# Attention on one core: the transposes of a head's probabilities, two head slots or three behind its scores

## The chip, the cores and the metric

The kernel runs on 1 of the 8 cores of a Trainium2 chip. The metric is the device time of one execution in microseconds (us); the median of three runs of the kernel before is 3332.74 us.

## What is computed

The input is one sequence of 1024 rows with 256 features. Four layers are added to it in turn: a state space layer, a block of attention and mixture of experts, an attention layer, and the same block again. So attention is computed three times, and only that is touched. Its core, cut from the reference (32 query heads, 8 key and value heads, head width 64, so each key head serves a group of 4 query heads):

```python
q = (h @ wq).reshape(B, S, NHEADS, HEAD_DIM)
k = (h @ wk).reshape(B, S, KVHEADS, HEAD_DIM)
v = (h @ wv).reshape(B, S, KVHEADS, HEAD_DIM)
q, k = _rope(q, k)
...
scores = jnp.einsum('bqhd,bkhd->bhqk', q, k) / np.float32(np.sqrt(HEAD_DIM))
scores = jnp.where(causal[None, None], scores, jnp.float32(-1e+30))
attn = jax.nn.softmax(scores, -1)
o = jnp.einsum('bhqk,bkhd->bqhd', attn, v).reshape(B, S, NHEADS * HEAD_DIM)
x = x + o @ wo
```

## The kernel before

`attention` (L236) is written once and called three times. Each engine has a program of its own, ordered by hand, and engines meet by semaphores that count up. Work is cut into 64 tiles: a tile `n` is one of 8 key heads (`group(n)`) and one block of 128 query rows (`tile(n)`, 0 to 7). Since the mask is causal, tile index t needs keys only up to (t + 1) * 128, so its scores are 128 to 1024 wide. The list `GROUP_TILE` mixes wide and narrow tiles: after a start of 0, 1, 2, 3 the indices go 4, 5, 0, 6, 1, 7, 2, 3 over and over. A tile has four query heads `h`, and `step(n, it)` handles one tile in four slots, one per head, on each engine. `spans` (L323) writes the first tiles out, runs the middle as a loop of 16 tiles and writes the last ones out.

What a head goes through, with the lines:

- PE: scores of head (n, h) into one of two pairs of PSUM banks (L375), and a matmul that adds the causal mask (L378).
- DVE: the negative maximum of each row, `nmax` (L537).
- ACT: `prob` = exp(scores + nmax), with row sums (L477). This is done in the next slot. There are two `prob` buffers in turn.
- PE: `prob` is transposed in blocks of 128 columns (L363) into PSUM banks 4 and 5. This is done two slots after the scores (`two_back`, L344). A head of five blocks or more uses both banks, in two chunks; a head of up to four blocks uses bank 4 if `h` is even and bank 5 if it is odd.
- ACT copies the transposed blocks to `pT_hi` in a rounded form (L467, second chunk L471), and DVE subtracts that from the bank to get the rest, `pT_lo` (L526, second chunk L532). After the subtraction the bank is free for the next transpose (`plo_done`, L360).
- PE multiplies `pT_hi` and `pT_lo` of all four heads with v (L443, L446): the first half in the fourth slot of the tile after, the second half in the first slot of the tile behind that one.

Before the transpose PE waits for the exp of that head (`exp_done`, L356) and for the bank. The scores of slot s write into the banks that the exp of slot s - 2 has read; since PE has waited for that exp just before, for the transpose, the scores have no wait of their own.

Each slot has further work for tiles ahead or behind. In the first slot PE projects q, k and v for tile n + 2 (L391) and DVE rotates them and splits v (L546 to L555) and normalises the output of tile n - 2 (L567). In the second slot PE transposes q (L401), ACT copies it (L483) and the rounded output (L490), and POOL takes the rest of the output (L595). In the third slot PE transposes k (L407) and the reciprocal row sums (L417), and ACT copies both (L503, L509). In the fourth slot PE does the output projection (L431) in twelve matmuls. In every slot ACT's order is: hi of two slots back, exp of one slot back, the further copies; DVE's order is: lo of two slots back, maximum of this slot, the further work.

Of the kernel before, what the change touches and what calls it, by code (L numbers as in the profile page):

```python
# [20 lines left out]
ACT = mybir.ActivationFunctionType  # L21
AX = mybir.AxisListType

P = 128
L = 1024
# [5 lines left out]
G = HQ // HKV  # L31
# [24 lines left out]
class Core:  # L56
# [16 lines left out]
    def sb(self, name, shape, dt=F32, ctx=None):  # L73
        return (ctx or self.ctx).enter_context(self.nc.sbuf_tensor(name, shape, dt))
# [8 lines left out]
    def count(self, sem, n, loop=None):  # L83


        if loop is None:
            assert n >= 1
            return self.before[sem] + n
        return loop[0] * loop[1] + (self.before[sem] + n)
# [146 lines left out]
def attention(c, h_parts, w, acc):  # L236
# [12 lines left out]
    s_of = lambda h: banks[:, 2 * (h % 2):2 * (h % 2) + 2, :].rearrange("p b n -> p (b n)")  # L249
# [15 lines left out]
    with ExitStack() as ctx:  # L265
        ph = c.phase
        c.phase += 1
        sb = lambda name, shape, dt=F32: c.sb(f"{name}{ph}", shape, dt, ctx)
# [4 lines left out]
        qT = [sb(f"qT{i}", [P, G, P], F32R) for i in range(2)]  # L273
        kT = [sb(f"kT{i}", [P, 2, L], F32R) for i in range(2)]
        vv = [sb(f"v{i}", [P, NT, 3, HD], F32R) for i in range(2)]
        prob = [sb(f"prob{i}", [P, L]) for i in range(2)]

        pT_hi, pT_lo = ([sb(f"pT_{x}{i}", [P, NT, G, P], F32R) for i in range(2)] for x in ("hi", "lo"))
        nmax = sb("nmax", [P, 4])
# [8 lines left out]
        def real(n, it):  # L288
            return it is not None or 0 <= n < STEPS

        def at(sem, n, j=1, it=None):

            k = per_step[sem]
            return count(sem, k * n + j, None if it is None else (it, k * BODY))
# [45 lines left out]
        def turned(b, tiles):  # L340

            return pt[b][:, 0:tiles * P].rearrange("p (j n) -> p j n", j=tiles)

        def two_back(n, h):  # L344
            return (n, h - 2) if h >= 2 else (n - 1, h + 2)

        with nc.Block() as block:
            @block.tensor
            def _(pe):
                def step(n, it):  # L350
                    for h in range(G):
                        n2, h2 = two_back(n, h)
                        i2 = (4 * n2 + h2) % 2

                        if real(n2, it):
                            pe.wait_ge(exp_done, at(exp_done, n2, h2 + 1, it))  # L356
                            for chunk, (bank, first, blocks) in enumerate(chunks(n2, h2)):
                                user = last_user(n2, h2, bank)
                                if user:
                                    pe.wait_ge(plo_done, at_lo(*user, it))  # L360
                                for j in range(blocks):
                                    jj = first + j
                                    ins = pe.transpose(pt[bank][:, j * P:(j + 1) * P],  # L363
                                                       prob[i2][:, jj * P:(jj + 1) * P], c.ident[:, :])
                                ins.then_inc(t1_done if chunk else t0_done, 1)
                        if real(n, it):
                            t, par = tile(n), group(n) % 2
                            if h == 0:
                                pe.wait_ge(qt_evac, at(qt_evac, n, 1, it))
                                pe.wait_ge(kt_evac, at(kt_evac, n, 1, it))  # L370
                            s_ps, width = s_of(h), (t + 1) * P
                            for lo in range(0, width, 512):
                                hi = min(lo + 512, width)
                                for part in range(2):
                                    pe.matmul(s_ps[:, lo:hi], qT[n % 2][:, h, :], kT[par][:, part, lo:hi],  # L375
                                              start=part == 0, stop=part == 1 and hi < width)

                            pe.matmul(s_ps[:, width - P:width], c.ident16[:, :], c.causal16[:, :],  # L378
                                      start=False, stop=True).then_inc(s_done, 1)
# [73 lines left out]
            @block.scalar  # L453
            def _(a):
                for part in range(2):
                    a.wait_ge(w.loaded[part], count(w.loaded[part], 16))
                    a.activation(w.parts[part][0][0][:, :, :], w.raw[part][:, :, :], ACT.Copy).then_inc(w.hi_done[part], 1)

                def step(n, it):
                    for h in range(G):  # L460
                        n2, h2 = two_back(n, h)
                        if real(n2, it):
                            a.wait_ge(t0_done, at(t0_done, n2, h2 + 1, it))
                            if h2 == 0 and real(n2 - 2, it):
                                a.wait_ge(pv_done, at(pv_done, n2 - 2, 1, it))
                            bank, _, tiles = chunks(n2, h2)[0]
                            a.activation(pT_hi[n2 % 2][:, 0:tiles, h2, :], turned(bank, tiles), ACT.Copy).then_inc(phi0_done, 1)  # L467
                            if tile(n2) >= 4:
                                bank, first, tiles = chunks(n2, h2)[1]
                                a.wait_ge(t1_done, at_late(t1_done, n2, h2, it))  # L470
                                a.activation(pT_hi[n2 % 2][:, first:first + tiles, h2, :], turned(bank, tiles),  # L471
                                             ACT.Copy).then_inc(phi1_done, 1)
                        n1, h1 = (n, h - 1) if h else (n - 1, 3)
                        if real(n1, it):
                            width = (tile(n1) + 1) * P
                            a.wait_ge(max_done, at(max_done, n1, h1 + 1, it))
                            a.activation(prob[h1 % 2][:, 0:width], s_of(h1)[:, 0:width], ACT.Exp,  # L477
                                         bias=nmax[:, h1:h1 + 1], scale=1.0,
                                         accum_out=sums[:, n1 % 2, h1:h1 + 1]).then_inc(exp_done, 1)
                        if h == 1 and real(n + 1, it):  # L480
                            a.wait_ge(qt_done, at(qt_done, n + 1, 1, it))

                            a.activation(qT[(n + 1) % 2][:, :, :].rearrange("p h n -> p (h n)"),  # L483
                                         shared, ACT.Copy, scale=float(HD) ** -0.5).then_inc(qt_evac, 1)
                        if h == 1 and real(n - 2, it):
                            m = n - 2
                            a.wait_ge(norm_done, at(norm_done, m, 1, it))
                            if real(m - 1, it):
                                a.wait_ge(op_done, at(op_done, m - 1, 1, it))
                            a.activation(oT_parts[0][:, :, :], oT[:, :, :], ACT.Copy).then_inc(ohi_done, 1)  # L490
                        if h == 3:
                            for part, t, freed in ((0, 2, proj_done), (1, 5, op_done)):
                                g = split_group(n, t, it)
                                if g is not None:
                                    if g >= 2 or it is not None:
                                        a.wait_ge(freed, at(freed, 8 * g - 7, 1, it))
                                    a.wait_ge(w.loaded[part], w.at(w.loaded[part], g, 16, it))
                                    a.activation(w.parts[part][g % 2][0][:, :, :], w.raw[part][:, :, :],
                                                 ACT.Copy).then_inc(w.hi_done[part], 1)
                        if h == 2 and real(n + 1, it):  # L500
                            m = n + 1
                            a.wait_ge(kt_done, at(kt_done, m, 1, it))
                            a.activation(kT[group(m) % 2][:, :, tile(m) * P:(tile(m) + 1) * P],  # L503
                                         shared[:, 0:2 * P].rearrange("p (a n) -> p a n", a=2), ACT.Copy).then_inc(kt_evac, 1)
                        if h == 2 and real(n - 1, it):
                            a.wait_ge(rt_done, at(rt_done, n - 1, 1, it))
                            if real(n - 2, it):
                                a.wait_ge(norm_done, at(norm_done, n - 2, 1, it))
                            a.activation(rec_rows[:, :], rec_ps, ACT.Copy).then_inc(rt_evac, 1)  # L509
                spans(a, step)  # L510

            @block.vector
            def _(v):
# [3 lines left out]

                def step(n, it):
                    for h in range(G):
                        n2, h2 = two_back(n, h)  # L520
                        if real(n2, it):
                            if h2 == 0 and real(n2 - 2, it):
                                v.wait_ge(pv_done, at(pv_done, n2 - 2, 1, it))
# [1127 lines left out]
```

## Time and profile before

| | |
|---|---|
| runs | 3327.60, 3332.74, 3348.33 us; median 3332.74 |
| profiled execution | span 3345.9 us from its first to its last instruction; the page gives no time of its own beside it |
| instructions | 56200, of these 18450 matmuls |
| busy | PE 2988.4, DVE 2210.2, ACT 1765.1, POOL 1241.3 us |

PE is the matmul engine, PEld its weight loads (they overlap matmuls), DVE, ACT and POOL the vector, scalar and general engines, SP the one that issues transfers. Idle time stands with the instruction that it precedes, and behind it the instruction of another engine that ended it, as far as semaphore events show. Idle time before an engine that is not the bound costs nothing. Ends of matmuls are modelled, since they are pipelined.

### The profile page before, as it was taken

The numbers are of one execution on the slowest core, as the hardware profiler recorded it, in microseconds if no ns is written. First come the engines' busy times: TensorE is split into PE (matmuls) and PEld (weight loads), VectorE is DVE, ScalarE is ACT, GpSimd is POOL, SyncE is SP. The second block draws the span as 40 slices with busy tenths as digits, with TensorE's granted clock in tenths as the row PEclk, the third lists the DMA queues.
The fourth block names the chain that finished last, engine by engine and source line by source line (L and its number), as shares of the span: only waits on it lengthen the run. The fifth ranks groups of instructions, "written<-read, shape, count | busy, mean of one in ns | idle before, by whom it ended". The sixth has DMA issues, their size and how long they took to land. (4 is left out here: it accounts for less than half of the span.)

```text
span 3345.9 us, 56200 instructions
## 1 busy us (share of the span) xinstructions
PE 2988.4 (89%) x18450; PEld 2468.2 (74%) x18450; DVE 2210.2 (66%) x4564; ACT 1765.1 (53%) x3989; POOL 1241.3 (37%) x1399
## 2 busy tenths in 40 slices
PE   5799689999999889979999999977999999997998
PEld 3466477777777778867777777766777777776887
DVE  5554467676777656666767777766767767774666
ACT  3222166666666533326666666655656656663333
POOL 1565344344444212224444344324344444431221
PEclk9676599999999989979999999997999999997999
DMA  1000000000000011100000000000000000001110
GB/s 45 1 1 0 29 12 12 13 6 13 12 7 1 5 53 47 47 29 12 12 13 12 7 12 7 1 18 17 12 13 12 8 13 12 1 1 38 48 47 32
DMA packets 16243, 57.07 MB, mean 17 GB/s; under 512 B 2016, under 2 KB 4960, under 8 KB 15968
## 3 DMA queue, kind: packets, MB, share of 16 engines
q1 hardware_dynamic: 15968, 53.59, 4.8%
q8 instruction: 150, 2.46, 0.3%
q14 instruction: 125, 1.02, 0.1%
HBM read 52.54 MB, written 1.05 MB: 16 GB/s over the span
## 5 line engine op out<-in xcount | busy, mean ns | idle before, releaser
L467 ACT ACTIVATE pT_hi<-banks 128x384 fp32r<-128x384 f32 (+3 forms) x768 | 360.5, 469 | 762.4 <-PE banks L363 760.4
L595 POOL TENSOR_TENSOR oT_lo<-oT,oT_hi 128x512 fp32r<-128x512 f32 x192 | 245.7, 1280 | 1283.7 <-ACT oT_hi L490 1283.7
L526 DVE TENSOR_TENSOR pT_lo<-banks,pT_hi 128x384 fp32r<-128x384 f32 (+3 forms) x768 | 401.4, 523 | 473.3 <-ACT pT_hi L467 467.7
L363 PE MATMUL banks<-ident,prob 128*128 128x128 f32 x3456 | 528.2, 280 | 136.7 <-ACT prob L477 84.7
L375 PE MATMUL banks<-kT,qT 128*128 128x512 f32 (+3 forms) x2304 | 606.6, 372 | 1.7 <-ACT kT L503 1.7
L363 PEld LDWEIGHTS banks<-ident,prob 128*128 128x128 f32 x3456 | 393.2, 141 | 281.0 <-DVE pT_lo L526 84.9
L537 DVE TENSOR_REDUCE nmax<-banks 128x1 f32<-128x768 f32 (+7 forms) x768 | 574.5, 748 | 25.2 <-PE banks L378 20.8
L477 ACT ACTIVATE prob<-banks,nmax 128x768 f32<-128x768 f32 (+7 forms) x768 | 573.6, 747 | 3.9 <-DVE nmax L537 3.9
L375 PEld LDWEIGHTS banks<-kT,qT 128*128 128x128 f32 x2304 | 384.0, 194 | 40.3 <-issue 2.8
L443 PE MATMUL banks<-pT_hi,v 128*128 128x512 f32 x864 | 342.5, 396 | 0.3 <-ACT rec_rows L509 0.2
L446 PE MATMUL banks<-pT_lo,v 128*128 128x512 f32 x864 | 341.7, 395 | 0.0
L903 POOL TENSOR_TENSOR w_lo<-w_raw,w_hi 128x1536 fp32r<-128x1536 f32 x30 | 105.2, 3507 | 406.5 <-ACT w_hi L833 406.5
L431 PE MATMUL banks<-wo_hi,oT_hi 128*128 128x256 f32 x768 | 233.2, 304 | 16.0 <-POOL oT_lo L595 16.0
L532 DVE TENSOR_TENSOR pT_lo<-banks,pT_hi 128x384 fp32r<-128x384 f32 (+1 forms) x384 | 236.9, 617 | 0.3
L431 PE MATMUL banks<-wo_hi,oT_lo 128*128 128x256 f32 x768 | 217.7, 284 | 0.0
L431 PE MATMUL banks<-wo_lo,oT_hi 128*128 128x256 f32 x768 | 217.2, 283 | 0.0
L808 PE MATMUL banks<-h_hi,w_hi 128*128 128x512 f32 x512 | 202.4, 395 | 13.8 <-PEq L658 13.8
L471 ACT ACTIVATE pT_hi<-banks 128x384 fp32r<-128x384 f32 (+1 forms) x384 | 210.0, 547 | 0.0
L808 PE MATMUL banks<-h_lo,w_hi 128*128 128x512 f32 x512 | 201.9, 394 | 0.0
L808 PE MATMUL banks<-h_hi,w_lo 128*128 128x512 f32 x512 | 200.9, 392 | 0.0
L847 ACT ACTIVATE hid_hi<-hid 128x512 fp32r<-128x512 f32 x128 | 81.0, 632 | 197.0 <-DVE hid L868 197.0
L567 DVE TENSOR_TENSOR oT<-banks,rec_rows 128x512 f32<-128x512 f32 x192 | 132.0, 687 | 77.3 <-PE banks L446 71.0
(195 smaller groups left out, 6689.8 us busy)
## 6 DMA issues: line engine op xcount, KB each, us to landing
w_raw<-in_experts SPq DMA_DIRECT2D x32, 768.0 KB, 4.3
wo_raw<-in_ffn_wo SPq DMA_DIRECT2D x16, 512.0 KB, 3.3
wqkv_raw<-in_ffn_wqkv SPq DMA_DIRECT2D x16, 384.0 KB, 3.1
wo_raw<-in_attn_wo SPq DMA_DIRECT2D x8, 512.0 KB, 3.3
wqkv_raw<-in_attn_wqkv SPq DMA_DIRECT2D x8, 384.0 KB, 3.1
mb_w_in<-in_w_in SPq DMA_DIRECT2D x1, 1344.0 KB, 7.7
x_res<-in_x SPq DMA_DIRECT2D x1, 1024.0 KB, 5.4
rope<-in_ffn_rope SPq DMA_DIRECT2D x2, 512.0 KB, 3.8
```

What stands on the lines that cost most here:

```text
L363: ins = pe.transpose(pt[bank][:, j * P:(j + 1) * P], prob[i2][:, jj * P:(jj + 1) * P], c.ident[:, :])
L375: pe.matmul(s_ps[:, lo:hi], qT[n % 2][:, h, :], kT[par][:, part, lo:hi], start=part == 0, stop=part == 1 and hi < width)
L431: ins = pe.matmul(shared[:, 0:D], oT_parts[op][:, q, :], wo[group(m) % 2][wp][:, q, :], start=i == 0, stop=i == 3 * G - 1)
L443: pe.matmul(o_ps, V[:, j, 1:3, :].rearrange("p a d -> p (a d)"), pT_hi[m % 2][:, j, :, :].rearrange("p h n -> p (h n)"), start=j == 0, sto ...
L446: ins = pe.matmul(o_ps, V[:, j, 0:2, :].rearrange("p a d -> p (a d)"), pT_lo[m % 2][:, j, :, :].rearrange("p h n -> p (h n)"), start=False ...
L467: a.activation(pT_hi[n2 % 2][:, 0:tiles, h2, :], turned(bank, tiles), ACT.Copy).then_inc(phi0_done, 1)
L477: a.activation(prob[h1 % 2][:, 0:width], s_of(h1)[:, 0:width], ACT.Exp, bias=nmax[:, h1:h1 + 1], scale=1.0, accum_out=sums[:, n1 % 2, h1:h ...
L526: v.tensor_tensor(pT_lo[n2 % 2][:, 0:tiles, h2, :], turned(bank, tiles), pT_hi[n2 % 2][:, 0:tiles, h2, :].bitcast(F32), ALU.subtract).then ...
L532: v.tensor_tensor(pT_lo[n2 % 2][:, first:first + tiles, h2, :], turned(bank, tiles), pT_hi[n2 % 2][:, first:first + tiles, h2, :].bitcast( ...
L537: v.tensor_reduce(nmax[:, h:h + 1], s_of(h)[:, 0:(tile(n) + 1) * P], AX.X, ALU.max, negate=True).then_inc(max_done, 1)
L595: g.tensor_tensor(oT_parts[1][:, :, :], oT[:, :, :], oT_parts[0][:, :, :].bitcast(F32), ALU.subtract).then_inc(olo_done, 1)
L808: ins = pe.matmul(banks[:, 2 * (unit % 2) + mat, :], W[wp][:, mat, k, m * P:(m + 1) * P], H[hp][:, k, s * 512:(s + 1) * 512], start=n == 0 ...
```

## The change

The transposes of a head's probabilities, with the hi copies and lo subtractions that follow them, are done three slots behind the scores in place of two, on PE, ACT and DVE alike. There are four probability buffers, one per head of a tile. The scores get a wait of their own for the exp of two slots before, which frees their banks.

```diff
-        prob = [sb(f"prob{i}", [P, L]) for i in range(2)]
+        prob = [sb(f"prob{i}", [P, L]) for i in range(G)]
...
-        def two_back(n, h):
-            return (n, h - 2) if h >= 2 else (n - 1, h + 2)
+        def earlier(n, h, k):
+            return (n, h - k) if h >= k else (n - 1, h + G - k)
+
+        LAG = 3
...
-                        n2, h2 = two_back(n, h)
-                        i2 = (4 * n2 + h2) % 2
-
+                        n2, h2 = earlier(n, h, LAG)
...
-                                                       prob[i2][:, jj * P:(jj + 1) * P], c.ident[:, :])
+                                                       prob[h2][:, jj * P:(jj + 1) * P], c.ident[:, :])
...
+                            n3, h3 = earlier(n, h, 2)
+                            if real(n3, it):
+                                pe.wait_ge(exp_done, at(exp_done, n3, h3 + 1, it))
                             s_ps, width = s_of(h), (t + 1) * P
...
-                            a.activation(prob[h1 % 2][:, 0:width], s_of(h1)[:, 0:width], ACT.Exp,
+                            a.activation(prob[h1][:, 0:width], s_of(h1)[:, 0:width], ACT.Exp,
...
-                        n2, h2 = two_back(n, h)
+                        n2, h2 = earlier(n, h, LAG)
```

The two lines at the end stand in the programs of ACT and DVE. In the changed kernel L363 keeps its number, and what stands behind it moves three lines down (L375 is L378 there, and so on).

How instructions move, at three places in the loop. Names carry a buffer number and then the 2 of the first attention call: prob32 is buffer 3; a semaphore in brackets is what the instruction waits for (at_exp the exp, at_plo the lo subtraction). First PE in the third slot of the 1024-wide tile, before:

```order
L356 REGISTER_ALU
L360 REGISTER_ALU [waits at_exp]
L363 MATMUL banks<-ident,prob02 128x128 [waits at_plo]
L363 MATMUL banks<-ident,prob02 128x128 x3
L360 REGISTER_ALU
L363 MATMUL banks<-ident,prob02 128x128 [waits at_plo]
L363 MATMUL banks<-ident,prob02 128x128 x3
L375 MATMUL banks<-kT02,qT12 128x512 x4
L378 MATMUL banks<-causal16,ident16 128x128
```

And the same slot in the changed kernel:

```order
L360 REGISTER_ALU [waits at_exp]
L363 MATMUL banks<-ident,prob32 128x128 [waits at_plo]
L363 MATMUL banks<-ident,prob32 128x128
L373 REGISTER_ALU
L378 MATMUL banks<-kT02,qT12 128x512 [waits at_exp]
L378 MATMUL banks<-kT02,qT12 128x512 x3
L381 MATMUL banks<-causal16,ident16 128x128
```

The transposes are now those of the last head of the tile before, two blocks in place of eight; a register operation and a wait for exp stand between them and the scores. Next ACT in the same tile, from the first exp to the second, before:

```order
L477 ACTIVATE prob02,sums2<-banks,nmax2 128x1024 [waits at_max]
L481 REGISTER_ALU
L483 ACTIVATE qT02<-banks 128x512 [waits at_qt]
L490 ACTIVATE oT_hi2<-oT2 128x512 [waits at_op,at_norm]
L467 ACTIVATE pT_hi12<-banks 128x4x128 [waits at_pv,at_t0]
L470 REGISTER_ALU
L471 ACTIVATE pT_hi12<-banks 128x4x128 [waits at_t1]
L476 REGISTER_ALU
L477 ACTIVATE prob12,sums2<-banks,nmax2 128x1024 [waits at_max]
```

And in the changed kernel:

```order
L480 ACTIVATE prob02,sums2<-banks,nmax2 128x1024 [waits at_max]
L484 REGISTER_ALU
L486 ACTIVATE qT02<-banks 128x512 [waits at_qt]
L493 ACTIVATE oT_hi2<-oT2 128x512 [waits at_op,at_norm]
L470 ACTIVATE pT_hi02<-banks 128x2x128 [waits at_t0]
L479 REGISTER_ALU
L480 ACTIVATE prob12,sums2<-banks,nmax2 128x1024 [waits at_max]
```

Between the two exps ACT copied the eight blocks of its own tile's first head, and now copies the two blocks of the narrow tile before. In the 384-wide tile that follows, the same stretch of ACT, before:

```order
L477 ACTIVATE prob02,sums2<-banks,nmax2 128x384 [waits at_max]
L481 REGISTER_ALU
L483 ACTIVATE qT12<-banks 128x512 [waits at_qt]
L490 ACTIVATE oT_hi2<-oT2 128x512 [waits at_op,at_norm]
L467 ACTIVATE pT_hi02<-banks 128x3x128 [waits at_pv,at_t0]
L476 REGISTER_ALU
L477 ACTIVATE prob12,sums2<-banks,nmax2 128x384 [waits at_max]
```

And in the changed kernel:

```order
L480 ACTIVATE prob02,sums2<-banks,nmax2 128x384 [waits at_max]
L484 REGISTER_ALU
L486 ACTIVATE qT12<-banks 128x512 [waits at_qt]
L493 ACTIVATE oT_hi2<-oT2 128x512 [waits at_op,at_norm]
L470 ACTIVATE pT_hi12<-banks 128x4x128 [waits at_t0]
L474 ACTIVATE pT_hi12<-banks 128x4x128 [waits at_t1]
L479 REGISTER_ALU
L480 ACTIVATE prob12,sums2<-banks,nmax2 128x384 [waits at_max]
```

Here the stretch gets the eight blocks of the wide tile before, where it had three of its own.

## Rows read from the trace of the kernel before

**Rows 1.** The page: the span, its first part, and the granted clock in 40 slices

```profile
span 3345.9 us, 56200 instructions
...
PE 2988.4 (89%) x18450; PEld 2468.2 (74%) x18450; DVE 2210.2 (66%) x4564; ACT 1765.1 (53%) x3989; POOL 1241.3 (37%) x1399
...
PEclk9676599999999989979999999997999999997999
```

**Rows 2.** Waits, whole span: engine, line <- releaser: us in total, times, longest

```profile
ACT pT_hi L467 <- PE banks L363: 760.4, 390, 5.6
...
PE banks L363 <- ACT prob L477: 84.7, 241, 0.8
...
PEld banks L378 <- issue: 82.9, 384, 0.3
...
PE banks L363 <- DVE pT_lo L526: 32.1, 83, 0.6
...
PE banks L363 <- issue: 16.7, 6, 3.7
```

**Rows 3.** Timeline of PE, 730 to 822 us: start, duration, instruction [idle before <- releaser]

```profile
735.98 0.76 PE L363 MATMUL banks<-ident,prob 128*128 128x128 f32 x5 [0.39 <-ACT prob L477]
738.42 0.76 PE L363 MATMUL banks<-ident,prob 128*128 128x128 f32 x5 [0.31 <-ACT prob L477]
...
747.69 0.87 PE L363 MATMUL banks<-ident,prob 128*128 128x128 f32 x6 [0.33 <-ACT prob L477]
750.34 0.87 PE L363 MATMUL banks<-ident,prob 128*128 128x128 f32 x6 [0.35 <-ACT prob L477]
...
759.46 0.33 PE L363 MATMUL banks<-ident,prob 128*128 128x128 f32 x1 [0.36 <-ACT prob L477]
760.98 0.32 PE L363 MATMUL banks<-ident,prob 128*128 128x128 f32 x1 [0.23 <-DVE pT_lo L526]
...
772.92 0.98 PE L363 MATMUL banks<-ident,prob 128*128 128x128 f32 x7 [0.51 <-ACT prob L477]
...
779.25 0.98 PE L363 MATMUL banks<-ident,prob 128*128 128x128 f32 x7 [0.33 <-ACT prob L477]
...
781.86 0.44 PE L363 MATMUL banks<-ident,prob 128*128 128x128 f32 x2 [0.41 <-DVE pT_lo L526]
...
793.18 1.09 PE L363 MATMUL banks<-ident,prob 128*128 128x128 f32 x8 [0.20 <-ACT prob L477]
796.34 1.09 PE L363 MATMUL banks<-ident,prob 128*128 128x128 f32 x8 [0.40 <-ACT prob L477]
...
805.71 0.55 PE L363 MATMUL banks<-ident,prob 128*128 128x128 f32 x3 [0.54 <-DVE pT_lo L526]
...
817.30 0.65 PE L363 MATMUL banks<-ident,prob 128*128 128x128 f32 x4 [0.35 <-ACT prob L477]
819.46 0.65 PE L363 MATMUL banks<-ident,prob 128*128 128x128 f32 x4 [0.31 <-DVE pT_lo L526]
```

**Rows 4.** Timeline of ACT and DVE in the 1024-wide tile, 794 to 796 us

```profile
794.04 0.59 ACT L467 ACTIVATE pT_hi<-banks 128x512 fp32r<-128x512 f32 x1
794.51 0.60 ACT L471 ACTIVATE pT_hi<-banks 128x512 fp32r<-128x512 f32 x1
...
795.34 0.68 DVE L532 TENSOR_TENSOR pT_lo<-banks,pT_hi 128x512 fp32r<-128x512 f32 x1
...
795.99 0.22 ACT L477 ACTIVATION_READ_ACCUMULATOR prob<-banks,nmax 128x1 f32 x1
```

**Rows 5.** Timeline of the second slots of the 128-, 256- and 384-wide tiles

```profile
759.11 0.55 DVE L532 TENSOR_TENSOR pT_lo<-banks,pT_hi 128x384 fp32r<-128x384 f32 x1
...
780.80 0.66 PE L401 MATMUL banks<-ident,qk_parts 128*128 128x128 f32 x4 [0.26 <-DVE v L555]
...
781.73 0.68 DVE L532 TENSOR_TENSOR pT_lo<-banks,pT_hi 128x512 fp32r<-128x512 f32 x1
...
805.57 0.68 DVE L532 TENSOR_TENSOR pT_lo<-banks,pT_hi 128x512 fp32r<-128x512 f32 x1
```

More of the change, by code:

```diff
@@ L519, in step @@
                     for h in range(G):
-                        n2, h2 = two_back(n, h)
+                        n2, h2 = earlier(n, h, LAG)
                         if real(n2, it):
```

## The prediction

> I call a head of a tile a slot (four per tile of 128 queries, 256 per attention call, three calls). T is the transpose of a head's probabilities on PE, hi the copy of it to pT_hi on ACT, lo the subtraction on DVE that ends the use of the PSUM bank, exp the activation that makes prob.
>
> **What bounds the kernel now.** First the page: PE is busy 89% of the span and no other engine comes near [rows 1]. The granted clock reads 9 of 10 throughout the three attention calls, except in the slices in which one begins or ends: near the upper of its two levels, 2.4 GHz, so what is left to gain there is idle time. So next the list of waits, kept to PE. Before T (L363) it stood still 84.7 us for exp, 32.1 us for lo and 16.7 us for "issue" [rows 2]. The last one is six gaps of up to 3.7 us, where PE itself is late and which no lag touches. The 84.7 + 32.1 = 116.8 us are what the change can reach, 3.5% of the span. ACT in turn waited 760.4 us for T [rows 2], but an engine that waits for the bound one costs nothing by that.
>
> Then the timeline of T in one period of the order of tiles, tile indices 4, 5, 0, 6, 1, 7, 2, 3 (92 us, from 730 to 822). All its waits are 14 [rows 3]: T of 5 blocks 0.39 + 0.31, of 6 blocks 0.33 + 0.35, of 1 block 0.36 + 0.23, of 7 blocks 0.51 and then 0.33, of 2 blocks 0.41, of 8 blocks 0.20 + 0.40, of 3 blocks 0.54, of 4 blocks 0.35 + 0.31. The sum is 5.02 us. The reader is to see that they stand in the third and fourth slot of a tile (0.33 apart, which stands in the second), never in the first.
>
> Why there: look at ACT in the 1024-wide tile [rows 4]. Its hi copies at 794.04 and 794.51 come behind two more copies that ACT owes in the second slot, so exp follows them and its accumulator read ends at 795.99 + 0.22 = 796.21. T starts at 796.34, 0.13 later: it waited for exp. The lo it needs had ended at 795.34 + 0.68 = 796.02. In the narrow tiles DVE is late instead: in the 2-block case T starts at 781.86, while DVE is still to end the second lo at 781.73 + 0.68 = 782.41 [rows 3, 5]. A "lo" label is not always lo: the 4-block T at 819.46 is that of an odd head in a narrow tile, which by the code uses the second bank, last used two heads before, so its 0.31 can only be exp's.
>
> **The change part by part.**
>
> *Removed: T's wait for the exp of the slot before.* T of slot s-3 needs an exp that ended more than a slot ago. What is late next is lo, at the same place of DVE's order as before, or the arrival of PE itself. Tile by tile of the period, from [rows 3, 4, 5]:
>
> - 5, 7 and 8 blocks' tiles: lo is in time. In the 1024-wide tile PE would have arrived at 796.34 - 0.40 - 0.20 = 795.74; T's first four blocks take 4 x 0.11 us and the second chunk needs lo at 796.02 + 0.05, which is met. Saved: 0.70 + 0.51 + 0.60 = 1.81. ACT is relieved there too: ahead of the second exp it now copies two blocks of the tile before, not eight of its own.
> - 6 and 4 blocks' tiles: 0.68 + 0.66 = 1.34, less some 0.2 that I allow for a lo or an exp that is then late by a tenth. Saved: 1.14.
> - 1 block's tile: the third slot's T is now that of the wide tile before, two chunks of 3 blocks. PE comes at 759.46 - 0.36 = 759.10; the second chunk needs the lo that ends at 759.11 + 0.55 = 759.66 (about 759.71 at PE). Total wait 0.28 in place of 0.36, and the 0.23 goes, since PE comes 5 blocks later. Saved: 0.31.
> - 2 blocks' tile: the 0.33 is not saved, since the next thing, the transposes of q (L401), already waits 0.26 for DVE's v [rows 5] and would wait 0.59. T then needs both lo of the wide tile: 0.41, three blocks of work (0.33), then until 782.41 + 0.05: 0.27 more. Saved: -0.27.
> - 3 blocks' tile: same pattern, 0.54, four blocks (0.44), then until 805.57 + 0.68 + 0.06 = 806.31, 0.16 more. Saved: -0.16.
>
> Sum: 1.81 + 1.14 + 0.31 - 0.27 - 0.16 = 2.83 of 5.02 us, 56%. Of 116.8 us that is 65.9 us.
>
> *Moved: hi and lo, one slot later on ACT and DVE, with their T.* The number is the same, as is their place in a slot. Only at the borders between wide and narrow tiles does a slot get another width, which the list above has counted. What is queued behind hi on ACT is exp and the copies of q, k and the reciprocal rows; behind lo on DVE the max. In a narrow tile the second exp comes some 0.7 us later (two wide hi ahead of it), and the scores that need it stand behind T, scores, k and rec transposes on PE, about 2 us of work. PV in the fourth slot needs the last lo of the tile before, now made one slot before it and no longer two; the output projection (twelve matmuls) stands in front of it on PE. Cost 0.
>
> *Added: a wait of the scores for exp(s-2).* The same exp was awaited by T ahead of them, so it ends at the same time, and now T lies in front as cover: 0.32 to 1.09 us [rows 3], against waits of at most 0.51. I take 0 for waiting (the 0.2 above holds the exceptions). For handling: 254 waits per call, 762 in all; the register operations per slot stay as many, one of them moves from ahead of T to ahead of the scores. From below: T of 5 blocks (0.76) has a register operation and a second wait in its middle, that of 4 blocks (0.65) has not, and the step of 0.11 is that of 5 to 6, 6 to 7 and 7 to 8 blocks (0.87, 0.98, 1.09) [rows 3]. So a satisfied wait costs under 0.01 us. From above: the nearest gap that isn't a wait for anyone is the weight load before the causal matmul, 82.9 us in 384 times, 0.216 us each [rows 2]: 165 us. I take 0, the row that has the same kind of wait on the same engine.
>
> *Added: two probability buffers* (8 KB per partition): no instruction, no transfer. *Fill and drain:* the last head of each call is transposed one slot later, where PE waited anyway; I allow 0 to 2 us per call, 2 us in all.
>
> The sum: 65.9 - 2 = 64 us, 1.9%. The profiled execution has a span of 3345.9 us [rows 1], 2.4 us under the slowest of the three runs (3348.33) and 13.2 above their median. Its span would be 3282. The gain is made of small waits that repeat in every run, so I take it from the median: 3332.7 - 64 = **3269 us**.
>
> **The rivals.**
>
> *A. As worked out*: 3269 us, from 3240 (all of the waits but the lo ones of the narrow tiles, with luck 93 us) to 3299 (half of the sum).
>
> *B. All waits go.* ACT and DVE have slack over a whole tile, and PE, once a slot ahead, might never meet them. 116.8 us: 3216 us. Against it: the lo in narrow tiles follow work that PE's own first slot hands to DVE, so DVE starts no earlier.
>
> *C. The wait changes its place only.* If in the second and third slot ACT, not PE, sets the pace, then PE just waits at the scores or at lo. For it: ACT runs back to back there [rows 4]. Against it: ACT stands idle before the tile's other slots, 760.4 us in all. 0 to 20 us are saved: 3323 us.
>
> *D. The added wait is paid in full, slower.* The scores can't be prepared behind T while a register operation and a wait stand between them: at each of 762 places PE runs dry for a moment. At 0.08 us each the gain is eaten (64 / 762), from 0.13 us it is over 1% slower; at 0.216 us the time is 3269 + 165 = 3434 us. Against it the step of 0.11 us.
>
> The Trainium skill (Advanced Engine Details and Errata, Network/Comms) states 50 to 100 ns for reading a semaphore's value from a sequencer. If each of the 762 were paid like that, an estimate by that page is 38 to 76 us more, 3307 to 3345 us; by the row of this trace it is nothing. A wait that is already met inside T shows no such cost, so the trace speaks against using that figure here.
>
> *E. The lag doesn't come about.* The order of the changed kernel shows prob buffers 0 to 3 in turn and the second exp wait at the scores, so hardly: 3333 us.
>
> **How the numbers follow.** A 0.65, B 0.10, C 0.15, D 0.08, E 0.02. One per cent (33 us) is about what a measurement of this kernel tells from no change. Faster by more: nearly all of A and B, 0.74. Within: a hundredth of A, C, E and 0.03 of D, 0.21. Slower: the rest of D, 0.05. The range from 3230 to 3325 us holds A, half of B, half of C and a little of D, eight in ten. The price of D's upper bound lies outside, at under 5%.
>
> **What would show it.** Right: T's waits for exp near 0 and those for lo still 30 to 55 us, in the third slot of the tiles that are 128, 256 and 384 wide; no wait over 10 us at the scores; the transposes of q waiting for DVE some 8 us longer than now (24 periods of 0.33); PE's busy time unchanged. C shows as new idle time before the scores (the line that is L375 now). D shows as "issue" or PE-queue idle before the scores, some 0.1 us in every slot. It is wrong in its main step if lo waits grow by what exp waits lose.

## The result and the profile after

The changed kernel takes 3231.35 us (median of 4 runs, 3226.36 to 3249.72) against 3330.17 us before (4 runs, 3327.53 to 3348.33). The ratio is 0.9695, 95% interval 0.9655 to 0.9736, so 3.05% or 102 us were saved. Forecast were 64 us, and the time lies at the low end of the range.

The page of the changed kernel, its span, first part and granted clock, answers to [rows 1]:

```profile
span 3232.5 us, 56299 instructions
...
PE 2952.9 (91%) x18450; PEld 2465.8 (76%) x18450; DVE 2202.1 (68%) x4564; ACT 1761.1 (54%) x3989; POOL 1241.9 (38%) x1399
...
PEclk8676699999999989988999999997999999998999
```

Between the two profiled executions lie 3345.9 - 3232.5 = 113.4 us, more than the ratio says. A part of that isn't the change's. The view of one line gives its first and last start. Before, the first projection and the last accumulation of attention:

```profile
L391 PE MATMUL banks<-wqkv_hi,h_hi x384: 334/419/689, 406.2 to 2981.1; 128*128 128x384 f32 x192
L572 DVE TENSOR_TENSOR u_res<-u_res,banks x128: 407/421/423, 440.6 to 3037.0; 128x256 f32<-128x256 f32 x128
```

After, the same two lines:

```profile
L394 PE MATMUL banks<-wqkv_hi,h_hi x384: 334/419/690, 393.0 to 2873.1; 128*128 128x384 f32 x192
L575 DVE TENSOR_TENSOR u_res<-u_res,banks x128: 407/416/423, 428.7 to 2923.9; 128x256 f32<-128x256 f32 x128
```

Attention starts 13.2 us earlier, behind instructions that the change doesn't touch; up to there the granted clock was 0.70 before and 0.73 after, and over the profiled runs of this study that start lies between 392.9 and 407.8 us. From there to the last accumulation it is 2630.8 us before and 2530.9 us after: 99.9 us, close to what the ratio gives. I call this the attention stretch and compare kernels by it. The stages that lie between the calls are in it too; the first gap between two calls is 321.7 us before and 322.1 after. The view of windows gives its length, PE's busy time, the number of matmuls and the granted clock (behind them the DMA share and GB/s), before:

```profile
406.20:3037.00 2630.80, 2393.96 (x15248) 0.97 0.04 14
```

And after:

```profile
393.00:2923.90 2530.90, 2371.33 (x15248) 0.97 0.05 15
```

So the clock was near its upper level in both. More finely, the trace's record of the clock has the lower level, 1.2 GHz, for 170 us of the stretch before and for 156 us after; at half speed the 14 us between them are worth at most 7.

The waits of PE, answering to [rows 2]; after an entry come us in total, times and the longest:

```profile
PE banks L363 <- DVE pT_lo L529: 38.6, 105, 1.1
...
PE banks L404 <- DVE v L558: 22.2, 33, 1.4
...
PE banks L363 <- issue: 15.4, 6, 3.7
...
PE banks L434 <- POOL oT_lo L598: 8.8, 3, 2.9
...
PE banks L378 <- ACT prob L480: 3.8, 24, 0.2
...
PE banks L363 <- ACT prob L480: 1.6, 6, 0.3
```

And two of them before, which were not shown:

```profile
PE banks L431 <- POOL oT_lo L595: 16.0, 27, 2.9
...
PE banks L401 <- DVE v L555: 12.6, 15, 1.4
```

The reader is to see that T's wait for exp went from 84.7 us in 241 times to 1.6 in 6, and that hardly any of it is listed again at the scores (3.8 us at L378; starts of matmuls, further down, tell more). The waits for lo and for v stayed or grew, as worked out. One wait that the prediction had not on its list shrank: the output projection's for POOL, by 7.2 us.

PE's timeline after, one period of tiles from 700 to 788 us, the rows that answer to [rows 3] (all rows of this stretch that carry an idle time are here):

```profile
702.41 0.73 PE L378 MATMUL banks<-kT,qT 128*128 128x512 f32 x2 [0.15 <-ACT prob L480]
...
712.48 0.55 PE L363 MATMUL banks<-ident,prob 128*128 128x128 f32 x3 [0.36 <-DVE pT_lo L529]
...
732.36 1.01 PE L363 MATMUL banks<-ident,prob 128*128 128x128 f32 x6 [0.15 <-DVE pT_lo L529]
...
734.48 0.33 PE L363 MATMUL banks<-ident,prob 128*128 128x128 f32 x1 [0.20 <-DVE pT_lo L529]
...
752.12 0.66 PE L404 MATMUL banks<-ident,qk_parts 128*128 128x128 f32 x4 [0.50 <-DVE v L558]
...
753.18 1.25 PE L363 MATMUL banks<-ident,prob 128*128 128x128 f32 x7 [0.41 <-DVE pT_lo L529]
...
776.10 1.25 PE L363 MATMUL banks<-ident,prob 128*128 128x128 f32 x8 [0.54 <-DVE pT_lo L529]
```

Fourteen waits of T became five, 5.02 us became 1.66; the q transposes wait 0.50 and one head's scores 0.15. The wait at 712.48 stands inside a T of 5 blocks, ahead of its second chunk. But there is a second reading in these rows. T of 6, 7 and 8 blocks lasts 1.01, 1.25 and 1.25 us here, where [rows 3] have 0.87, 0.98 and 1.09: a wait for lo at the second chunk, inside the group, of 0.14, 0.27 and 0.16 us, shows as busy time, not as idle time.

That idle time isn't the whole price of a wait shows best at one T of 8 blocks at the same place, behind the transposes of the reciprocals in the 1024-wide tile. Before (the T itself, at 796.34 with 0.40 idle, is in [rows 3]):

```profile
795.33 0.60 PE L417 MATMUL banks<-ident,rec 128*128 128x128 f32 x4
...
797.18 1.17 PE L375 MATMUL banks<-kT,qT 128*128 128x512 f32 x4
...
799.96 0.39 PE L446 MATMUL banks<-pT_lo,v 128*128 128x512 f32 x1
800.19 1.03 PE L363 MATMUL banks<-ident,prob 128*128 128x128 f32 x8
800.98 0.60 PE L375 MATMUL banks<-kT,qT 128*128 128x384 f32 x2
```

After:

```profile
766.33 0.60 PE L420 MATMUL banks<-ident,rec 128*128 128x128 f32 x4
766.76 1.04 PE L363 MATMUL banks<-ident,prob 128*128 128x128 f32 x8
767.56 1.17 PE L378 MATMUL banks<-kT,qT 128*128 128x512 f32 x4
```

Read starts, not durations. From the reciprocals' start to the scores' start it is 797.18 - 795.33 = 1.85 us before and 767.56 - 766.33 = 1.23 after: 0.62 saved where the label said 0.40. In an unbroken stream the next matmul starts before the record of the last one ends: T at 766.76 starts 0.17 before 766.33 + 0.60, and before the change the unhindered T at 800.19 starts 0.16 before 799.96 + 0.39. A wait loses that overlap as well, and T itself then takes 0.05 longer to the next start (0.84 against 0.79 or 0.80).

Starts also tell of a wait that no label shows. These are T of 2 blocks and the scores behind it in the second and in the third slot of the same 1024-wide tile, in the changed kernel:

```profile
763.04 0.38 PE L363 MATMUL banks<-ident,prob 128*128 128x128 f32 x2
763.18 1.18 PE L378 MATMUL banks<-kT,qT 128*128 128x512 f32 x4
...
764.71 0.38 PE L363 MATMUL banks<-ident,prob 128*128 128x128 f32 x2
764.99 1.20 PE L378 MATMUL banks<-kT,qT 128*128 128x512 f32 x4
```

And the end of the exp that the second of these scores waits for:

```profile
764.74 0.20 ACT L480 ACTIVATION_READ_ACCUMULATOR prob<-banks,nmax 128x1 f32 x1
```

In the second slot the scores start 0.14 us behind T, in the third 0.28, which is 0.05 after the exp ended (764.94). That is a wait of 0.14 without idle time.

The same can be summed over all heads, from the starts of single matmuls in those parts of the traces in which the clock is at its upper level: how much later does a start come than in a slot that waits for nothing? T starts 185.7 us late before, in 408 places, and 121.1 of these us show as idle time. After it is 55.0 us in 120 places, 35.4 of them shown. So in both kernels a wait of T costs on average 0.16 us beside its label. The scores start 3.8 us late before and 33.0 after, of which 3.9 show. So T lost 131 us of waiting, and 29 of them came back at the scores, nearly all of it counted as busy time.

### The profile page after: what moved, and what is told of

Its sections match the earlier page's. It is cut to its first block and busy times, and to the rows that moved or that the text cites. A ratio compares the mean times of both kernels' runs of the same rounds, so it can differ in the third digit from the quotient of the medians.

```text
span 3232.5 us, 56299 instructions
## 1 busy us (share of the span) xinstructions
PE 2952.9 (91%) x18450; PEld 2465.8 (76%) x18450; DVE 2202.1 (68%) x4564; ACT 1761.1 (54%) x3989; POOL 1241.9 (38%) x1399
## 5 line engine op out<-in xcount | busy, mean ns | idle before, releaser
L378 PE MATMUL banks<-kT,qT 128*128 128x512 f32 (+3 forms) x2304 | 611.3, 374 | 6.2 <-ACT prob L480 3.8
L363 PE MATMUL banks<-ident,prob 128*128 128x128 f32 x3456 | 532.4, 277 | 57.9 <-DVE pT_lo L529 38.6
L480 ACT ACTIVATE prob<-banks,nmax 128x768 f32<-128x768 f32 (+7 forms) x768 | 580.9, 756 | 3.9 <-DVE nmax L540 3.9
L363 PEld LDWEIGHTS banks<-ident,prob 128*128 128x128 f32 x3456 | 405.4, 141 | 154.8 <-DVE pT_lo L529 59.3
L378 PEld LDWEIGHTS banks<-kT,qT 128*128 128x128 f32 x2304 | 380.9, 192 | 70.2 <-ACT prob L480 22.2
```

The lines of the kernel that those rows point to most:

```text
L363: ins = pe.transpose(pt[bank][:, j * P:(j + 1) * P], prob[h2][:, jj * P:(jj + 1) * P], c.ident[:, :])
L480: a.activation(prob[h1][:, 0:width], s_of(h1)[:, 0:width], ACT.Exp, bias=nmax[:, h1:h1 + 1], scale=1.0, accum_out=sums[:, n1 % 2, h1:h1 + ...
```

## The experiments

Each is an edit of the changed kernel. The table has the ratio to the kernel before, which ran beside each (95% interval), the attention stretch of the profiled run, PE's idle time ahead of the instructions of attention, summed over its lines in the view of groups, and the rest, which is the stretch less that idle time.

| kernel | ratio | stretch | idle | rest |
|---|---|---|---|---|
| before | 1 | 2630.8 | 199.1 | 2431.7 |
| changed | 0.9695 [0.9655, 0.9736] | 2530.9 | 122.0 | 2408.9 |
| lag2_four | 1.0001 [0.9975, 1.0026] | 2618.5 | 194.5 | 2424.0 |
| lag3_wait_first | 0.9969 [0.9943, 0.9996] | 2609.8 | 192.3 | 2417.5 |
| break_each | 1.0259 [1.0203, 1.0315] | 2709.5 | 166.7 | 2542.8 |
| break_half | 0.9944 [0.9914, 0.9974] | 2600.1 | 145.6 | 2454.5 |
| norm_late | 0.9826 [0.9779, 0.9872] | 2572.7 | 147.3 | 2425.4 |
| lag4 | 0.9873 [0.9815, 0.9930] | 2571.9 | 146.4 | 2425.5 |
| reorder | 0.9870 [0.9819, 0.9922] | 2580.6 | 141.3 | 2439.3 |
| reorder_lag2 | 1.0260 [1.0207, 1.0312] | 2703.0 | 267.4 | 2435.6 |

The kernel before and lag2_four are alike in time, and their stretches differ by 12.3 us, the rests by 7.7. So much a single profile leaves uncertain. Most of it may be the clock: in lag2_four it is at the lower level for 151 us of the stretch, against 170, which at half speed is worth up to 9.6 us.

**Lag 2, with the added wait and four buffers (lag2_four).**

```diff
-        LAG = 3
+        LAG = 2
```

> The changed kernel with the transposes back at two slots behind the scores: four probability buffers and the second wait for exp at the scores stay, but that wait is met already (T just waited for the same exp). Theory (the lag does it all, the added wait and the buffers cost nothing): 3330 us, ratio to before 0.995 to 1.005; T waits some 117 us for exp and lo, PE busy some 2988 us, no wait at the scores. Rival (a wait costs something even where it is met, 0.05 to 0.1 us for each of 762): 38 to 76 us slower than before.

The ratio is 1.0001, and T's wait for exp is back:

```profile
PE banks L363 <- ACT prob L480: 82.9, 237, 0.8
...
PE banks L363 <- DVE pT_lo L529: 33.3, 86, 0.6
```

The 762 added waits and the two buffers cost nothing that can be measured: the interval's upper end, 0.26% of 3330 us, allows 9 us, some 0.01 us each. The scores' starts agree: they come 3.8 us late in all, as before the change. So rival D falls for a wait that is already met. The Trainium skill (Advanced Engine Details and Errata, Network/Comms) states 50 to 100 ns for reading a semaphore's value from a sequencer; the measurement shows that this isn't the price of such a wait.

**Lag 3, but T waits for the newer exp (lag3_wait_first).** The transposes are those of three slots back, and yet the exp of two slots back is awaited ahead of them.

```diff
-                            pe.wait_ge(exp_done, at(exp_done, n2, h2 + 1, it))
+                            n3, h3 = earlier(n, h, 2)
+                            if real(n3, it):
+                                pe.wait_ge(exp_done, at(exp_done, n3, h3 + 1, it))
+                            else:
+                                pe.wait_ge(exp_done, at(exp_done, n2, h2 + 1, it))
```

> The changed kernel at lag 3, but PE waits for exp(s-2) ahead of T again, as before the change. The theory for the 35 us that PE's busy time lost: each time PE runs dry it loses, beside the idle time that the profile shows, 0.1 to 0.2 us that the profile counts as busy (the end of the matmul ahead and the start of the one behind are no longer overlapped). It expects waits for exp of 40 to 85 us at T, PE's busy time up by 10 to 35 us from 2953, time 3280 to 3330. Rival (busy time fell since the clock was granted a little higher, 0.937 for 0.933): busy time stays at 2953 within 8 us and the time grows by the idle time only. Rival (the order of ACT's copies does it, not the place of the wait): time stays near 3231, waits for exp under 15 us.

```profile
PE banks L367 <- ACT prob L484: 101.5, 316, 0.8
...
PE banks L367 <- DVE pT_lo L533: 26.7, 53, 1.1
```

The time is as expected, the wait larger than I expected (40 to 85 us). Of the 3.05% only 0.31% are left. The scores are back at 3.8 us by their starts, and T is late by 199.8, of which 133.2 show. PE's busy time on the page, 2963.5 us, grew by 10.6, the low end of the 10 to 35 that I expected, and the rest of the stretch by 8.6: no more than a single profile leaves uncertain, so the rival that only shown idle time counts isn't refuted by this run's busy time. By the starts two things work against each other here: the hidden part of T's waits grew by 47 us, and that of the scores' waits shrank by 25. So the gain comes from what PE has in hand while the exp ends: T in front of the wait instead of behind it. Moving the copies on ACT and DVE by a slot is worth little by itself, and the rival that it does all falls.

**A break at every slot (break_each).** Ahead of the scores PE waits for its own T to end. That wait needs no other engine, so it prices the break of PE's stream alone. It stands in 759 places, not in 762: the first three slots of a call have no T.

```diff
+                            if real(n2, it):
+                                pe.wait_ge(t0_done, at(t0_done, n2, h2 + 1, it))
+                                if tile(n2) >= 4:
+                                    pe.wait_ge(t1_done, at_late(t1_done, n2, h2, it))
```

> The changed kernel with one more wait ahead of the scores in every slot: for the transposes that PE itself has just issued. No other engine is waited for, so PE runs dry once a slot, 762 times. Theory (a break costs hidden time beside idle time): PE's busy time up by 0.1 to 0.2 us a break, 76 to 150 us over 2953, the idle time before the scores some 0.05 to 0.15 us a break, time 3330 to 3480. Rival (a break costs only the idle time that is shown): busy time within 15 us of 2953, time up by the idle time alone, 3270 to 3350.

The page and the groups of the scores and of T (busy, mean ns | idle before):

```profile
PE 3097.5 (91%) x18450; PEld 2484.3 (73%) x18450; DVE 2219.3 (65%) x4564; ACT 1772.1 (52%) x3989; POOL 1238.4 (36%) x1399
...
L382 PE MATMUL banks<-kT,qT 128*128 128x512 f32 (+3 forms) x2304 | 608.0, 372 | 89.0 <-PE banks L363 11.2
...
L363 PE MATMUL banks<-ident,prob 128*128 128x128 f32 x3456 | 525.6, 276 | 31.6 <-DVE pT_lo L533 15.5
```

Compare them with the same two groups of the changed kernel:

```profile
L378 PE MATMUL banks<-kT,qT 128*128 128x512 f32 (+3 forms) x2304 | 611.3, 374 | 6.2 <-ACT prob L480 3.8
...
L363 PE MATMUL banks<-ident,prob 128*128 128x128 f32 x3456 | 532.4, 277 | 57.9 <-DVE pT_lo L529 38.6
```

The scores have 82.8 us more idle time ahead of them, 0.11 per break, of which the list of waits names only 11.2 (it leaves short gaps out). Beside that PE's busy time grew by 3097.5 - 2952.9 = 144.6 us. Of these 11.5 lie ahead of the first call, where nothing was changed; the rest of the stretch grew by 2542.8 - 2408.9 = 133.9 us, 0.18 per break, although the sum of the durations of T and of the scores fell (611.3 + 532.4 in the changed kernel, 608.0 + 525.6 here). More busy time from no longer matmuls can only be lost overlap. Its timeline shows it, T of 8 blocks and the scores behind it:

```profile
804.43 1.04 PE L363 MATMUL banks<-ident,prob 128*128 128x128 f32 x8
805.53 1.19 PE L382 MATMUL banks<-kT,qT 128*128 128x512 f32 x4
```

From start to start 1.10 us, where the changed kernel has 0.80 (766.76 to 767.56): 0.30 per break, of which 0.06 is a gap. All in all the ratio rose by 0.0564, 188 us, 0.25 per break; the rest of the 0.30 was given back at later waits, as for lo (38.6 to 15.5 us).

**A break at every second slot (break_half).** The same lines under `if h % 2 == 0 and real(n2, it):`, 378 places (381 in the expectation).

> The changed kernel with PE made to wait for its own transposes ahead of the scores in the first and third slot of a tile only, 381 places in place of the 762 of the run before this. Theory (each break of PE's stream costs about 0.19 us that the profile counts as busy, 144.6 us in 762): PE's busy time 3025 us within 15, time some 90 us over the changed kernel, 3310 to 3335. Rival (the cost is not one per break, but a slowing of the whole, as by the clock): no reason for the half; busy time nearer to 2953 or to 3097 than to the middle.

The ratio rose by 0.0249, 83 us or 0.22 per break. Busy time rose by 3011.1 - 2952.9 = 58.2 us on the page, of which 13.1 lie ahead of the first call; the rest of the stretch rose by 2454.5 - 2408.9 = 45.6 us, 0.12 per break. So the cost goes with the number of breaks, though less than in proportion: 45.6 is a third of 133.9, not half. At the break itself the price is the same: in the third slots the scores start 0.36 us later than in an unhindered slot, in this run as in break_each. What differs is what later waits give back, per break more here: for lo 14.4 us over 378 breaks (24.2 are left), against 23.1 over 759.

**The normalisation one slot later (norm_late).** The 38.6 us for lo were blamed on DVE's normalisation at the end of the first slot; it is moved behind the second slot's lo.

```diff
+                        if h == 1 and real(n - 2, it):
...
-                        if h == 0 and real(n - 2, it):
```

> The changed kernel with DVE's normalisation of the output (0.69 us) moved from the end of a tile's first slot to behind lo and ahead of the maximum of its second slot. Theory (the waits for lo that are left, 38.6 us, come from DVE's order at the start of a narrow tile): waits for lo at T fall under 15 us, the wait of the q transposes for v stays near 22, time 3190 to 3220. Rival (ACT's hi copies are late there, or the wide tiles pay for the later maximum what the narrow ones gain): waits for lo stay at 30 to 45 us or new waits at the scores take their place, time 3225 to 3245.

It is slower than the changed kernel, by 1.3% of before, and this theory falls:

```profile
PE banks L363 <- DVE pT_lo L529: 50.8, 105, 1.1
...
PE banks L420 <- DVE rec L571: 8.9, 48, 0.3
```

The lateness went one slot on: on ACT the rounded output stands ahead of the next hi and now waits for the later normalisation, and in the timeline a T of 3 blocks in the fourth slot waits for its lo:

```profile
711.80 0.55 PE L363 MATMUL banks<-ident,prob 128*128 128x128 f32 x3 [0.68 <-DVE pT_lo L529]
```

In the changed kernel the waits of that length stand in the third slot (0.54 at 776.10).

**Lag 4 (lag4).** `LAG = 4`, nothing else.

> The changed kernel with the transposes four slots behind the scores. Theory (from lag 3 on no exp is late, and the waits for lo that are left come from DVE's order in narrow tiles): waits for lo at T 30 to 50 us as at lag 3, waits at the scores 0; the last head of a tile is now transposed in the slot in which PV needs it, so PV (L446) waits now and then; time 3225 to 3265. Rival (every slot more of lag gives more slack): time under 3215.

```profile
PE banks L363 <- DVE pT_lo L529: 32.0, 87, 1.1
...
PE banks L378 <- ACT prob L480: 27.4, 96, 0.4
```

A miss: slower than lag 3 (0.9873, and the intervals don't meet). Now the scores wait for exp 27.4 us in place of 3.8. With another slot between, a narrow tile's exps stand behind the wide copies of the tile before for longer; that reason is argued, not tried.

**DVE and ACT reordered for an early lo (reorder).** DVE does the second slot's lo first, then the reciprocal, then the normalisation; ACT's rounded output goes to the third slot.

```diff
-                        if h == 1 and real(n - 2, it):
...
+                        if h == 2 and real(n - 2, it):
...
+                        if h == 1 and real(n - 1, it):
...
+                            v.reciprocal(rec[:, m % 2, :], sums[:, m % 2, :]).then_inc(rec_done, 1)
+                        if h == 1 and real(n - 2, it):
```

> The changed kernel with three moves together: DVE's normalisation stands behind lo in the second slot, the reciprocal right ahead of it, and ACT's rounded copy of the output behind hi in the third slot, ahead of exp. Theory (moving the normalisation alone made hi late, since ACT's copy of the output stood ahead of hi and waited for it; with hi ahead of that copy neither is late): waits for lo at T under 20 us, for the reciprocal under 4 us, PE's busy time at most 2955, time 3170 to 3215. Rival (the later maximum or the later rest of the output on POOL costs as much): waits at the scores or of the output projection (L434) of 20 us or more, time 3225 to 3280.

```profile
PE banks L434 <- POOL oT_lo L598: 30.9, 48, 2.9
...
PE banks L378 <- ACT prob L486: 22.1, 81, 0.4
...
PE banks L363 <- DVE pT_lo L529: 6.8, 24, 1.1
```

The waits for lo all but went (38.6 to 6.8 us), and the time still rose by 1.75% of before, to 3287 us by the ratio, above both forecasts: POOL, which takes the rest of the output behind ACT, comes late for the output projection, and the scores wait for exp. In the changed kernel the order on DVE and ACT is better as it stands.

**The same with lag 2 (reorder_lag2).** Would that order have cured lag 2 as well?

> The same three moves with the transposes two slots behind the scores. Theory (at two slots exp ends T's wait, whatever DVE's order): waits for exp at T 60 to 110 us, time 3280 to 3335. Rival (DVE's and ACT's order was the cause of the late exp too, so that the lag was only one way to cure it): waits for exp under 40 us, time under 3260.

No: T waits 173.5 us for exp in 361 times, and the ratio is 1.026, worse than I expected.

## Why the prediction was right in direction and short in size

**Right.** T's wait for exp goes, from 84.7 to 1.6 us, and T itself covers most of it at the scores; lag2_four and lag3_wait_first show that neither the wait nor the buffers but the place of the wait does it. Lo stays at 38.6 us (30 to 55 were forecast), the q transposes wait 9.6 us longer (8 forecast), and the idle time before the scores stays under 10 us. The tile-by-tile reading of who is late next was good to a hundredth in the third slots of the narrow tiles: 0.15 + 0.14 = 0.29 us in the 128-wide one (0.28 forecast), 0.41 + 0.27 in the 256-wide and 0.54 + 0.16 in the 384-wide one (both as forecast), the last term of each inside T. For the whole period 5.02 - 2.83 = 2.19 us were to be left, with the 0.26 that the q transposes waited already 2.45. Measured are 1.66 + 0.50 + 0.15 = 2.31 with a label and 0.57 inside T, 2.88. Not foreseen were the 0.36 in the T of 5 blocks and the 0.20 in the fourth slot of the 128-wide tile. That a met wait costs 0 was right too.

**The step that failed** is "PE's busy time unchanged", that is, the term that priced each wait of [rows 3] at the idle time in its label: a wait of T costs 0.16 us more than that. The same fault, durations read for starts, stands in the step that took "0 for waiting" at the scores because T lies in front "as cover: 0.32 to 1.09 us". From start to start an unhindered T of 1 to 8 blocks covers only 0.03 to 0.79 us, and the scores wait 29 us more than before. The first made the forecast gain too small, the second too large; the first weighed more. The working of the 99.9 us by terms:

- Forecast by the sum over the period's tiles: 65.9 us.
- Shown idle time fell by 199.1 - 122.0 = 77.1 us, 11.2 more than that. T (136.7 to 57.9), the scores (1.7 to 6.2) and the q transposes (13.0 to 22.5) make 64.8 of it, so the forecast of the shown waits held. What it left out, because it kept to T, are the output projection's wait for POOL (7.2 us less) and the wait of the reciprocals' transposes for DVE (5.6 us, gone). Why POOL came earlier in 24 places was not tried.
- The rest of the stretch fell by 2431.7 - 2408.9 = 22.8 us, with the same matmuls. This is the largest missing term. By the starts the hidden part of T's waits fell by 45 us (185.7 - 121.1 to 55.0 - 35.4) and that of the scores' waits grew by 25 (3.8 to 33.0 - 3.9), which leaves 20. Up to 7 us may be the clock. Of the page's 35.5 us less busy time the other 12.7 lie outside the stretch, ahead of the first call, where the granted clock was 0.73 in place of 0.70.
- The 2 us for fill and drain didn't show.

That a break costs PE more than its label is shown, by break_each (0.18 us of busy time each) and break_half (0.12), at the T of 8 blocks (0.62 saved for a label of 0.40) and by the starts of 408 waits (0.16 each). How large the hidden gain is in all is less sure: against lag2_four, which takes the same time as the kernel before, the rest fell by 2424.0 - 2408.9 = 15.1 us and not by 22.8. Nor does a count of waits give the rest: norm_late, lag4 and reorder have 16 to 30 us more of it than the changed kernel with only some 20 to 60 waits more.

The Trainium skill (Perfetto Trace Analysis, the note at its head) says that busy time of matmuls is a bad measure of how close a kernel is to the roofline, because matmuls are pipelined. The trace agrees that busy time isn't work: 133.9 us of it appeared in the stretch of break_each without one more matmul.

**The rivals.** Of A, even its low end (93 us, all of the shown waits but lo's) was passed. B came close in time (3216) and not in kind: 38.6 us for lo remain. C falls as the whole account, since 102 us were saved and not 0 to 20; but a part of the wait did only change its place, the 29 us at the scores, of which the idle time shows 3.9. D falls with lag2_four: what costs is not the wait but a wait that isn't met, or one that breaks the stream, as break_each. The clock explains little of this. Runs of one kernel do follow it (of 13 runs of the kernel before beside lag4, the fastest took 3319 us at 0.942, the slowest 3357 at 0.930). But at the same granted clock, 0.933, the kernel before took 3348.33 us and the changed one 3249.72, which is 98.6 less.

The prediction told the six gaps called "issue" as PE itself being late. They are much alike before and after (16.7 and 15.4 us), and no transpose is missing from the trace that could fill them: T has 3456 in both, as the program issues (3 calls, 8 key heads, 4 heads each, 36 blocks). What PE does in these gaps stays open. No term rested on it.

## What to carry to other kernels

A matmul stream that waits often is priced from start to start: to each labelled wait add the overlap that is lost, here 0.16 us, about half as much again as a typical wait of 0.35 us. Price the cover of a group of matmuls in the same way: T of 2 blocks has a duration of 0.38 us and covers 0.14. Put the wait for a slow neighbour behind work that is already ready; the place of the wait was worth 2.7 of the 3.05%. And lengthening the distance further, or clearing the next late wait by reordering its engine, made things worse here three times: each time another engine's work became the late one.

## What the runs showed of the hardware

A wait of PE that is met costs at most some 0.01 us (762 of them, ratio 1.0001, upper end of the interval 1.0026). A wait of T that isn't met costs 0.16 us beside the idle time in its label (408 of them before, 120 after). A wait that holds the next matmul until the last one has ended costs 0.30 us from start to start behind a T of five blocks or more and 0.39 behind a narrower one (medians in break_each), and 0.25 us of kernel time over 759 of them, most of it counted as busy; in the list of waits only 11.2 us of some 188 were to be seen.
